# Routing of a mixture-of-experts layer inside a fused Mamba-and-experts kernel: prefixes in PSUM, token ids by iota, logits copied by ScalarE

**Profiler page.** The page is one execution under the profiler, slowest core; times in us unless marked ns, Lnnn a source line. Parts: engine busy times, 40 slices in busy tenths (PEclk is TensorE's granted clock), DMA queues, the critical chain, the costliest instruction groups (busy, mean ns, idle before and its releaser), DMA issues.

```text
span 917.4 us, 17822 instructions
## 1 busy us (share of the span) xinstructions
PE 708.5 (77%) x5348; PEld 455.5 (50%) x5349; DVE 591.2 (64%) x1148; ACT 472.4 (51%) x791; POOL 499.8 (54%) x428
## 2 busy tenths in 40 slices
PE   3143688776868669587785778799999999999992
PEld 1011132232413324133241556688888888888882
DVE  5999979788696886968879263665543333333330
ACT  3243345655456464554643817367755555555550
POOL 3377788766968878787796306342222323222222
PEclk9995677787877777768797888989999999999997
DMA  6999501001121121211202113355532333232322
GB/s 209 298 297 297 143 24 57 26 12 58 48 64 42 36 76 41 64 43 35 64 24 62 47 58 86 91 144 146 152 61 48 48 49 52 47 52 47 47 23 23
DMA packets 63984, 74.30 MB, mean 81 GB/s; under 512 B 5895, under 2 KB 57646, under 8 KB 63664
## 3 DMA queue, kind: packets, MB, share of 16 engines
q1 hardware_dynamic: 51632, 57.90, 21.9%
q0 software_dynamic: 12288, 15.58, 10.1%
HBM read 31.44 MB, written 43.52 MB: 82 GB/s over the span
## 4 chain that ended last, share of the span: by engine, by line
PE 58%; DVE 14%; ACT 9%; issue 6%; POOL 0%; DMA 0%; POOLq 0%; ACTq 0%; DVEq 0%
PE bank L1800 6%; PE bank L1802 6%; PE bank L1801 6%; PE ybank L1719 6%; DVE weights L1232 4%; PE pre L1732 4%; PE pre L1824 3%; PE pre L1826 3%; PE pre L1825 3%; PE ybank L1824 3%; PE ybank L1825 3%; PE ybank L1826 3%; PE bank L1661 2%; ACT arena L874 2%; PE bank L1700 2%
## 5 line engine op out<-in xcount | busy, mean ns | idle before, releaser
L772 POOL DMA_INDIRECT out<-arena x64 | 102.8, 1607 | 226.8 <-DVE arena L1531 197.4
L750 POOL TENSOR_TENSOR weights<-weights,arena 128x512 f32<-128x512 f32 x128 | 184.8, 1445 | 45.5 <-DVE weights L1238 30.2
L1800 PE MATMUL bank<-arena,weights 128*128 128x256 f16 x512 | 141.9, 277 | 14.9 <-issue 7.3
L945 ACT ACTIVATE arena<-bank 128x512 f32<-128x512 f32 x128 | 76.4, 597 | 131.9 <-PE bank L1802 126.9
L1512 DVE SCALAR_TENSOR_TENSOR arena<-arena 128x512 f16<-128x512 f32 x128 | 87.4, 690 | 85.6 <-ACT arena L949 85.3
L1801 PE MATMUL bank<-arena,weights 128*128 128x256 f16 x512 | 141.3, 276 | 0.0
L1802 PE MATMUL bank<-arena,weights 128*128 128x256 f16 x512 | 140.9, 275 | 0.0
L874 ACT ACTIVATE arena<-bank 128x504 f32<-128x504 f32 x100 | 59.4, 594 | 128.4 <-PE bank L1661 125.4
L1661 PE MATMUL bank<-arena 64*128 64x256 f16 x256 | 61.1, 328 | 54.3 <-DVE arena L1155 15.2
L1719 PE MATMUL ybank<-weights,sel 128*32 128x512 f32 x512 | 98.7, 857 | 0.0
L726 POOL TENSOR_TENSOR weights<-weights,arena 128x504 f32<-128x504 f32 x55 | 70.7, 1285 | 49.1 <-DVE weights L1232 47.3
(11 more groups left out here) (285 smaller groups left out, 1602.3 us busy)
## 6 DMA issues: line engine op xcount, KB each, us to landing
dispatch_rows<-weights SPq DMA_DIRECT2D x18, 1192.5 KB, 16.3
arena<-in_w SPq DMA_DIRECT2D x64, 256.0 KB, 3.3
arena<-dispatch_rows SPq DMA_DIRECT2D x33, 265.0 KB, 2.9
out<-rows SPq DMA_DIRECT2D x8, 512.0 KB, 3.2
weights<-in_a_log SPq DMA_DIRECT2D x1, 2048.0 KB, 10.5
weights<-level_scratch SPq DMA_DIRECT2D x1, 1024.0 KB, 5.6
out<-arena POOLq DMA_INDIRECT x64, 3.8
weights<-in_w_inT SPq DMA_DIRECT2D x2, 256.0 KB, 2.9
```

Source lines behind the costliest of these rows:

```text
L750: g.tensor_tensor(pair, pair, c_sb[c % 2].unsqueeze(1).to_broadcast([P, 2, PAIRS]), ALU.mult).then_inc(odd_p, 1)
L772: g.indirect_dma_start(out=out, out_offset=bass.IndirectOffsetOnAxis(tok_i[s][:, k:k + 1], 0), in_=y_sb[s][:, k, :], in_offset=None, compu ...
L1800: mm(o, wh, x_T[s][:, 0, c, :], start=(c == 0), stop=False)
```

**Starting point.**

| what | value |
|---|---|
| median of 3 runs | 914.47 us (914.23 to 916.13) |
| the profiled execution's own time | 919.17 us |
| its span | 917.4 us |
| TensorE busy | 708.5 us (77%) |
| VectorE busy | 591.2 us (64%) |
| GpSimd busy | 499.8 us (54%) |
| ScalarE busy | 472.4 us (51%) |
| VectorE busy, 220 to 300 us | 62.12 of 80 us |
| GpSimd busy, 220 to 300 us | 64.90 of 80 us |
| TensorE busy, 220 to 300 us | 62.50 of 80 us |
| TensorE busy, 620 to 700 us | 80.00 of 80 us |

**Computes.**

```python
C = max(1, int(CAP_FACTOR * N / E * K))          # 1280 places per expert and per choice k
logits = x_flat @ router_w.T
probs = jax.nn.softmax(logits, axis=-1)
top_v, top_i = jax.lax.top_k(probs, K)
for k in range(K):
    eid = top_i[:, k]
    onehot = jax.nn.one_hot(eid, E, dtype=jnp.int32)
    pos = jnp.take_along_axis(jnp.cumsum(onehot, axis=0), eid[:, None], axis=1)[:, 0] - 1
    keep = pos < C
    slot = jnp.where(keep, eid * C + pos, E * C)
    ...
```

**Change tried.** Four parts. (1) Instead of one product for the prefix inside a tile and one for the tile's totals, TensorE now adds the totals of the earlier tiles onto the prefixes in PSUM, and sums the four totals in PSUM; VectorE adds the running count `seen` once, reading PSUM directly, where it copied both results and chained four additions. (2) The place of a row is computed in fewer operations: minimum and addition are fused, and the penalty of a dropped row is added per expert before the one-hot product, not after it. (3) GpSimd writes the token ids by an `iota` just before a chunk's first scatter, where VectorE kept them in `tok_f` and converted them. (4) ScalarE copies the logits out of PSUM at its step 18 of the chunk, where VectorE did so at its step 17. VectorE's routing steps go from 13 and 12 to 11 and 7. The bank of the counts is signalled free by the second step of `place`, not by the first. The rest of the diff lets the two tile lists read `seen` in its new shape, after a wait on the same signal.

```diff
@@ -293,16 +292,12 @@
         top = sb("top", [P, 3, TILES])
         hot = sb("hot", [P, TILES, 2, NE], bf16)
         dif = sb("dif", [P, TILES, NE])
-        seen = sb("seen", [P, TILES + 1, 2 * NE])
-        counts = sb("counts", [P, 2, TILES * 2 * NE])
+        seen = sb("seen", [P, 2 * NE])
         pos = sb("pos", [P, TILES, 2, NE])
-        kept = sb("kept", [P, TILES, 2, NE])
         slot = sb("slot", [P, TILES, NE])
         mul1 = sb("mul1", [P, TILES, 2, NE])
-        mul2 = sb("mul2", [P, TILES, 2, NE])
         red1 = sb("red1", [P, TILES, 2])
-        red2 = sb("red2", [P, TILES, 2])
-        drop = sb("drop", [P, TILES, 2])
+        drop = sb("drop", [P, TILES, 2, NE])
         slot_i = [sb(f"slot_i{k}", [P, TILES, 2], i32) for k in range(2)]
 
         REGION_TILES = REGION // TT
...
@@ -373,8 +368,11 @@
         def logit_bank(cp):
             return item_bank("L", cp, 0)[:, 0:TILES * NE].rearrange("p (j e) -> p j e", e=NE)
 
-        def count_bank(cp):
-            return item_bank("N", cp, 0)[:, 0:2 * P].rearrange("p (k f) -> p k f", k=2)[:, :, 0:TILES * 2 * NE]
+        def places_bank(cp):
+            return item_bank("N", cp, 0)[:, 0:TILES * 2 * NE].rearrange("p (j f) -> p j f", j=TILES)
+
+        def totals_bank(cp):
+            return item_bank("N", cp, 0)[:, P:P + 2 * NE]
 
         yb = [ybank, pre[:, 0:CHUNK], pre[:, CHUNK:2 * CHUNK]]
 
...
@@ -753,6 +749,10 @@
                 if j == 0 and k == 0:
                     pool.wait_ge(route_done, cp + 1)
                     pool.wait_ge(rows_init, 16 * (2 * INIT_PARTS + 1))
+                    wait(pool, scattered[cp % 2], 16 * 2 * TILES * (cp // 2))
+                    g.iota(payload[cp % 2][:, :, XW - 1:XW].bitcast(i32), pattern=[[P, TILES], [0, 1]], base=cp * CHUNK,
+                           channel_multiplier=1).then_inc(ids_ready, 1)
+                    pool.wait_ge(ids_ready, cp + 1)
                 g.indirect_dma_start(
                     out=rows_dram, out_offset=bass.IndirectOffsetOnAxis(slot_i[cp % 2][:, j, k:k + 1], 0),
                     in_=payload[cp % 2][:, j, :], in_offset=None, bounds_check=last_row,
...
@@ -922,6 +922,10 @@
                     for j in range(2 * (q - A_NORM2), 2 * (q - A_NORM2) + 2):
                         A(rows4[:, j, :], rows4[:, j, :], ACT.Identity, bias=nrm[:, 3, j:j + 1],
                           scale=nrm[:, 2, j:j + 1]).then_inc(x2_ready, 1)
+                if q == A_LOGITS:
+                    act.wait_ge(b_ready, b_at["L", cp, 0] + 1)
+                    wait(act, hot_ready, cp)
+                    A(lg[:, :, :], logit_bank(cp), ACT.Copy).then_inc(logit_taken, 1)
                 if q == A_HIGH:
                     act.wait_ge(x2_ready, TILES * cp + TILES)
 
...
@@ -1337,73 +1341,59 @@
 
             def choose(cp, i):
                 if i == 0:
-                    dve.wait_ge(b_ready, b_at["L", cp, 0] + 1)
-                    v.tensor_copy(lg[:, :, :], logit_bank(cp)).then_inc(logit_taken, 1)
-                    return
-                if i == 1:
                     dve.wait_ge(logit_taken, cp + 1)
-                after()
-                if i < 4:
-                    first_max(lg[:, :, :], 0, i - 1)
+                else:
+                    after()
+                if i < 3:
+                    first_max(lg[:, :, :], 0, i)
+                elif i == 3:
+                    done(first_max(lg[:, :, :], 0, 3))
                 elif i == 4:
-                    done(first_max(lg[:, :, :], 0, 3))
-                elif i == 5:
                     done(v.scalar_tensor_tensor(lg2[:, :, :], hot[:, :, 0, :], -1.0e30, lg[:, :, :], ALU.mult, ALU.add))
-                elif i < 9:
-                    first_max(lg2[:, :, :], 1, i - 6)
+                elif i < 8:
+                    first_max(lg2[:, :, :], 1, i - 5)
+                elif i == 8:
+                    first_max(lg2[:, :, :], 1, 3).then_inc(hot_ready, 1)
                 elif i == 9:
-                    first_max(lg2[:, :, :], 1, 3).then_inc(hot_ready, 1)
-                elif i == 10:
 
                     dve.wait_ge(hot_ready, cp + 1)
                     done(v.tensor_tensor(top[:, 2, :], top[:, 0, :], top[:, 1, :], ALU.subtract))
                     done(v.tensor_tensor(dif[:, :, :], hot[:, :, 0, :], hot[:, :, 1, :], ALU.subtract))
-                elif i == 11:
+                else:
                     done(v.tensor_tensor(payload[cp % 2][:, :, HID:HID + NE], dif[:, :, :],
                                          top[:, 2, :].unsqueeze(2).to_broadcast([P, TILES, NE]), ALU.mult))
-                    done(v.tensor_scalar(tok_f[:, :], tok_f[:, :], float(CHUNK), None, ALU.add))
-                else:
-                    done(v.tensor_copy(payload[cp % 2][:, :, XW - 1:XW].bitcast(i32), tok_f[:, :].unsqueeze(2)))
-
-            CHOOSE_STEPS, PLACE_STEPS = 13, 12
+
+            CHOOSE_STEPS, PLACE_STEPS = 11, 7
 
             def place(cp, i):
                 flat = "p j k e -> p j (k e)"
+                pairs = [P, TILES, 2, NE]
                 if i == 0:
                     dve.wait_ge(b_ready, b_at["N", cp, 0] + 1)
-                    v.tensor_copy(counts[:, :, :], count_bank(cp)).then_inc(cnt_taken, 1)
+                    wait(dve, cnt_taken, cp)
+                    done(v.tensor_tensor(pos[:, :, :, :].rearrange(flat), places_bank(cp),
+                                         seen[:, :].unsqueeze(1).to_broadcast([P, TILES, 2 * NE]), ALU.add))
                     return
+                after()
                 if i == 1:
-                    dve.wait_ge(cnt_taken, cp + 1)
-                after()
-                if i < 5:
-                    done(v.tensor_tensor(seen[:, i, :], counts[:, 1, (i - 1) * 2 * NE:i * 2 * NE], seen[:, i - 1, :],
+                    v.tensor_tensor(seen[:, :], totals_bank(cp), seen[:, :], ALU.add).then_inc(cnt_taken, 1)
+                    done(v.scalar_tensor_tensor(slot[:, :, :], pos[:, :, 1, :], float(CAP),
+                                                row_base[:, :].unsqueeze(1).to_broadcast([P, TILES, NE]), ALU.min, ALU.add))
+                    done(v.tensor_scalar(drop[:, :, :, :].rearrange(flat), pos[:, :, :, :].rearrange(flat), float(CAP), DROP,
+                                         ALU.is_gt, ALU.mult))
+                elif i == 2:
+                    done(v.scalar_tensor_tensor(slot[:, :, :], pos[:, :, 0, :], float(CAP), slot[:, :, :], ALU.min, ALU.add))
+                elif i == 3:
+                    done(v.tensor_tensor(drop[:, :, :, :], drop[:, :, :, :], slot[:, :, :].unsqueeze(2).to_broadcast(pairs),
                                          ALU.add))
+                elif i == 4:
+                    done(v.tensor_tensor(mul1[:, :, :, :].rearrange(flat), hot[:, :, :, :].rearrange(flat),
+                                         drop[:, :, :, :].rearrange(flat), ALU.mult))
                 elif i == 5:
-
-                    done(v.tensor_tensor(pos[:, :, :, :].rearrange(flat),
-                                         counts[:, 0, :].rearrange("p (j f) -> p j f", j=TILES), seen[:, 0:TILES, :], ALU.add))
-                elif i == 6:
-                    done(v.tensor_copy(seen[:, 0, :], seen[:, TILES, :]))
-                    done(v.tensor_scalar(kept[:, :, :, :].rearrange(flat), pos[:, :, :, :].rearrange(flat), float(CAP),
-                                         None, ALU.min))
-                    done(v.tensor_tensor(mul2[:, :, :, :].rearrange(flat), hot[:, :, :, :].rearrange(flat),
-                                         pos[:, :, :, :].rearrange(flat), ALU.mult))
-                elif i == 7:
-                    done(v.tensor_tensor(slot[:, :, :], kept[:, :, 0, :], kept[:, :, 1, :], ALU.add))
-                    done(v.tensor_reduce(red2[:, :, :], mul2[:, :, :, :], AX.X, ALU.add))
-                elif i == 8:
-                    done(v.tensor_tensor(slot[:, :, :], slot[:, :, :],
-                                         row_base[:, :].unsqueeze(1).to_broadcast([P, TILES, NE]), ALU.add))
-                    done(v.tensor_scalar(drop[:, :, :], red2[:, :, :], float(CAP), DROP, ALU.is_gt, ALU.mult))
-                elif i == 9:
-                    for k in range(2):
-                        done(v.tensor_tensor(mul1[:, :, k, :], hot[:, :, k, :], slot[:, :, :], ALU.mult))
-                elif i == 10:
                     done(v.tensor_reduce(red1[:, :, :], mul1[:, :, :, :], AX.X, ALU.add))
                 else:
 
-                    v.tensor_tensor(slot_i[cp % 2][:, :, :], red1[:, :, :], drop[:, :, :], ALU.add).then_inc(route_done, 1)
+                    v.tensor_copy(slot_i[cp % 2][:, :, :], red1[:, :, :]).then_inc(route_done, 1)
                     dve.wait_ge(route_done, cp + 1)
 
             def routing(cp, q, odd):
...
@@ -1762,8 +1754,14 @@
                 bank_free("N", cp, 0)
                 pe.wait_ge(hot_ready, cp + 1)
                 oh = hot[:, :, :, :].rearrange("p j k e -> p (j k e)")
```

(27 more changed lines are left out.)

**Outcome.** New time over old: 0.9884, so faster.

The changed kernel took 904.32 us (median of 4 runs, 903.01 to 904.99) against 914.9 us: the ratio is 0.9884, with a 95% interval from 0.9864 to 0.9904.

The account below looks back on a forecast made before the run. No engine is full during the scans, but VectorE has no gap through routing and the next scan waits behind it. 11 us won over six chunks less about 3 us given back gives 8 us: 906.5 us, range 898 to 914 (8 in 10).

Parts of the forecast that it names:

- VectorE's full stretch beside the scans sets the pace: Routing steps of a chunk: VectorE has no gap, the next scan waits; routing and accompanying work cost some 6.7 us per chunk.
- 3 us of VectorE time less per chunk: VectorE routing: three count additions, the token cast and eight or so small operations go, estimated 3 us in all per chunk.
- 1.8 us of it won per chunk in six chunks, 11 us, and 3 us given back, so 8 us: Path of six chunks: 1.8 us won each, 11 us; next to nothing in the last two; about 3 us given back.
- the forecast's net: Per chunk over six chunks: a gain of 1.3 us, set against a possible 2 us loss in the slower case.
- the terms behind the 1.8 us: VectorE per chunk: additions 1.05 us, cast 1.0 us, eight or so small operations; 3 us in all, part of it waiting.
- the three additions to the counts (1.05 us) and the cast (1.0 us) are the two large terms: VectorE per chunk: three of four running-count additions at 351 ns each, 1.05 us, and the token cast, 1.0 us, go.
- a wait for GpSimd may pass to the next operation: Token cast: 1.28 us beside a GpSimd multiply, 0.17 us when quiet; its wait may move on, since the multiplies stay.
- 3 us given back by the wait for ScalarE's copy, the six more products and the ids on GpSimd: Logits wait perhaps 0.4 us per chunk, six more small TensorE products, ids before GpSimd's first scatter: about 3 us in all.
- The way to a slower end, ScalarE standing at the logits: ScalarE's logits copy delays scan inputs, counts' bank a product: 2 us lost per chunk, about 919 us; slower-by-over-0.2% chance 0.10.

**Why the time fell, and where the prediction was right and wrong.**

The main cause is where one small VectorE operation stood. Between the scans of groups 11 and 12 of each chunk that has routing beside it, VectorE converted the token ids to integers: four values per partition, 1.28 us long because it ended with a GpSimd multiply. TensorE waited for the second of the two scans to free its bank, 4.52 us in the chunk that was read. The kernel in which the same addition and cast only stand seven steps later took 905.15 us against 914.75 us, though nothing was taken from VectorE; the cast then lasted 0.20 us, the scans stood 3.8 us apart for 5.2 us, and TensorE waited 2.8 us. With the ids written by GpSimd alone it took 907.13 us, and with the ids and ScalarE's copy of the logits, but the old 17 place operations, 903.48 us, as much as the whole change (904.32 us).

The shorter gap alone doesn't account for everything. The copy of the logits by ScalarE lets the choosing begin one step earlier; as the only change it narrowed the same gap to 3.80 us, and the kernel didn't become faster (its runs spread from 909 to 923 us). In its trace the distance from scan 8 to 9 grew by 0.5 us, and three of its five chunks, in which TensorE was granted 0.71 to 0.74 of its clock, lasted 56.8 to 57.6 us, the other two, at 0.78 and 0.81, 54.4 and 55.5 us. With the cast only moved, the five chunks were granted 0.78 to 0.81 and lasted 54.6 to 54.9 us. That kernel's chunks are 1.9 us shorter than before on average: 1.4 us is the gap itself, and 0.8 us stands at the end of the chunk, where nothing was taken away; small losses elsewhere make up the rest. Whether the granted clock brings part of this, or only follows TensorE's shorter waits, no run here separates.

- **That VectorE's full stretch beside the scans sets the pace, and that the change acts there:** right. Chunks 2 to 6 took 56.7 us each before and 54.5 after, the last list of tiles was written 15.7 us earlier in the traces (580.17 us for 595.86), and the spans ended 14.8 us apart, 3 us of which belong to the one execution traced before.
- **3 us of VectorE time less per chunk:** right; its busy time fell from 591.2 to 568.5 us, 2.8 us per chunk.
- **1.8 us of it won per chunk in six chunks, 11 us, and 3 us given back, so 8 us:** near in the sum. The chunks became 2.2 us shorter, with all that was given back already in it, where the forecast's net is 1.3 us; over the five measured ones that is 11.1 us. That it came so near is partly luck: of the terms behind the 1.8 us, those of the places brought nothing, and the cast with its place brought more than its 1.0 us.
- **That the three additions to the counts (1.05 us) and the cast (1.0 us) are the two large terms:** this step failed. The cast carried the gain; the additions, and all else in the places, carried nothing. With the places alone the kernel took 913.88 us (ratio 0.9997). The forecast took VectorE's stretch as one sum in which every microsecond is worth the same. In fact the time saved in the places went into a weight conversion that waited longer (1.76 us for 0.68 us) and into idle time before the next chunk's first scan (3.39 us for 2.09 us); before, GpSimd's multiply had waited there instead (1.83 us for 1.3 us).
- **That a wait for GpSimd may pass to the next operation:** right, and seen in operations that weren't changed. The 64 weight conversions took 1013 ns each for 894, 7.6 us more in all. The difference of the two logits took 815 ns for 254, 4.5 us more, while the operations that write `hot`, just before it, took 6.7 us less. But it was applied evenly, and it isn't even: moved seven steps on, the cast lost its wait, for in the chunk that was read it came 0.17 us before the end of a multiply, and the operations behind its old place, which read one input from PSUM, ran beside GpSimd's multiply at their usual 0.68 and 0.86 us. Behind the places stood the weight conversion, with both inputs in SBUF, and took the wait over.
- **3 us given back by the wait for ScalarE's copy, the six more products and the ids on GpSimd:** the waits named were priced too dear, and another cost was left out. In the three kernels with ScalarE's copy and nothing added (the whole change among them) the distance from scan 8 to 9 was 4.4 us, in the four without it 3.8 to 4.0 us: the earlier choosing puts a comparison of 0.63 us before that scan, where a copy of 0.18 us stood. Over six chunks that is some 3 us. VectorE waited 0.8 us in all for the copy, and an iota took about 0.14 us, by this row of the instructions that touch the payload (min, median, max in ns):

```profile
L753 POOL IOTA payload<- x4: 130/137/144, 224.9 to 533.5; 128x4 int32 x4
```

- **The way to a slower end, ScalarE standing at the logits:** it didn't happen with the whole change. In the kernel with ScalarE's copy as the only change most runs were slower, about 921 us; why, no trace here shows.

That GpSimd's work holds a VectorE operation is seen in its ends: the cast ended at 318.34 us and GpSimd's multiply at 318.30 us, and in the last chunks, with GpSimd quiet, the cast took 0.17 us. The Trainium skill (page "SBUF — State Buffer", section "SBUF: two separate sides") says that VectorE and GpSimd share a pair of ports as an exclusive lock, held for a whole instruction, and that VectorE needs it in a 2-port mode or, against a GpSimd operation that reads SBUF, with two SBUF inputs. The traces agree in kind: of the weight conversion, with two inputs in SBUF, and GpSimd's multiply one was held each time (the conversion 1.76 us for 0.68 us, or the multiply 1.83 us for 1.3 us), while the scans and the additions to `rows`, which read one input from PSUM, took their 1.2 and 0.43 us beside the multiplies and without them. The cast has a single input; whether it ran in such a mode no run here shows. That an operation with a single input can be held is seen once more with ScalarE's copy alone: there the addition to the same four values took 1.10 us and ended 0.02 us after a multiply, and the cast behind it, which started 0.01 us before the next multiply, took 0.17 us.

**What to carry to other kernels.**

Where two engines hand work over step by step, read the distances between consecutive hand-overs, and look for the one that the partner waits for longest; here an operation was worth most in that gap, and eight taken out behind it were worth nothing. That holds for taking out: eleven small operations put into the changed kernel cost 13.1 us, and two of the three distances that grew were others. A shorter gap is not yet a shorter kernel, though: the same gap narrowed by another change brought no time, so measure the whole chunk too, with the partner's granted clock. Before removing operations, try to move the longest small one to a step behind the hand-over: here that alone brought nine tenths of the gain. An operation on four values with a mean of 1 us, and 0.17 us where the neighbour is quiet, was held by that neighbour here, and removing it brings something only if no other operation takes the hold over before the next hand-over.

**What the runs showed of the hardware.**

A VectorE cast of 128x4 values took 0.17 to 0.20 us free and 1.28 us beside a GpSimd multiply of 1.26 us. An addition of 32 values per partition took 1178 ns on average at one step and one of 16 values 353 ns at others, in the same kernel. Eleven such additions per chunk, off all data paths, cost 13.1 us, more than the eleven operations that the change took out had cost. Where a VectorE conversion with two SBUF inputs and a GpSimd multiply overlapped, they took 0.68 and 1.83 us when they started within 0.01 us of each other, and 1.76 and 1.32 us when the conversion started 0.11 us later. Beside the scans, the stretch from scan 4 to scan 8 of a chunk took 16.9 to 17.9 us where TensorE was granted 0.90 of its clock and 18.5 to 19.3 us where it was granted 0.82.
